# Relative-position terms near the diagonal: fp32 products over repeated tokens against bf16 products and a skewed scratch

### What does this kernel compute?

```python
rel = arange(t)[None, :] - arange(t)[:, None]
rel_pos = clip(rel + 64, 0, 127)
p2c_pos = clip(-rel + 64, 0, 127)
scores = einsum('bhqd,bhkd->bhqk', Q, K) * scale
pos_key = (rel_emb @ Wpk.T + bpk).reshape(128, 16, 8)
c2p = einsum('bhqd,shd->bhqs', Q, pos_key) * scale
c2p = take_along_axis(c2p, rel_pos, axis=-1)
pos_query = (rel_emb @ Wpq.T + bpq).reshape(128, 16, 8)
p2c = einsum('bhkd,shd->bhks', K, pos_query) * scale
p2c = swapaxes(take_along_axis(p2c, p2c_pos, axis=-1), -1, -2)
probs = softmax(scores + c2p + p2c, axis=-1)
ctx = einsum('bhqk,bhkd->bhqd', probs, V)
```

### What does the change do?

The position products now are taken unshifted, as bf16 products of the split operands (48 rows) with the split position table: `c2p` for four query tiles, or `p2c` for four key tiles, fill one bank of 4 x 128 columns. The table has its clamped end column subtracted, so that the rest can be zero. ScalarE copies a bank to `ext`, GpSimd widens it with 128 columns that repeat the end column, and SyncE writes it (1 KB per row and tile) to a scratch in HBM with rows of 384 words. It is read back with a row step of 383 words, which shifts each row by one: into `c_win` (queries on partitions) and `p_win` (keys on partitions). VectorE adds `c_win` to the window as it evicts it; `p_win` is transposed into the window's bank on TensorE, as `c2p` was before. The window's own product now has 57 rows instead of 48. These writes and reads stand ahead of the next head's loads in SyncE's queue. The order of the near and far units is new, GpSimd subtracts the row maxima of a head in the next head's pass, between its widenings, and the margins of the scratch are zeroed once in setup.

```diff
+            for i in range(NT):
+                for w, (a0, a1) in enumerate(((0, P - 1), (2 * P, PITCH))):
+                    store(scratch["skew"][w, i, :, a0:a1].rearrange("(a r) e -> r a e", a=1), zeros[:, :, 0:a1 - a0])
...
-        near = [[n] for n in range(N_C2P + N_WIN)]
-        near += [[BLANK, n, n + 1] for n in range(N_C2P + N_WIN, N_NEAR, 2)]
...
+        groups = [([0, 1], 3), ([2, 3], 4), ([4, 5], 4), ([6, 7], 20)]
+        first = N_TAB
+        groups += [([first, first + 1], 5), ([first + 2, first + 3], 5)]
+        strip = first + N_WIN
+        groups += [([BLANK, strip, strip + 1], 5), ([first + 4, first + 5], 5), ([first + 6, first + 7], 5),
+                   ([BLANK, strip + 2, strip + 3], 8)]
...
+            def skewed(w, group, rows, at):
+                first, last = rows
+                src = scratch["skew"][w, group * TG:(group + 1) * TG, first:last, :]
+                (tile, _), (row, _), (one, _) = src.ap
+                return bass.AP(src.tensor, src.offset + at, [[row - one, last - first], [tile, TG], [one, WIN]])
...
+                sp.dma_start(scratch["skew"][w, group * TG:(group + 1) * TG, :, lo:lo + 2 * P].rearrange("i r e -> r i e"),
+                             ext[:, slot, :, :]).then_inc(ext_out[slot], 16)
...
+                sp.dma_start(c_win[:, tiles, :], skewed(0, group, (0, P), P - 1)).then_inc(c_in[group], 16)
+                sp.dma_start(p_win[0:SPAN, tiles, :], skewed(1, group, (0, SPAN), P - 1 - SPAN)
+                             ).then_inc(p_in[group], 16)
+                sp.dma_start(p_win[SPAN:P, tiles, :], skewed(1, group, (SPAN, P), P - 1)).then_inc(p_in[group], 16)
...
+                    for u in range(N_TAB):
+                        write_skew(ha, u)
+                        if u % 2 and u > 1:
+                            read_skew(ha, u // 2 - 1)
+                    read_skew(ha, NT // TG - 1)
...
-                    nc.gpsimd.tensor_tensor(v, v, class_mask[:, None, :].to_broadcast([P, T // CL, CL]), ALU.mult
-                                            ).then_inc(tables_ok[w], 1)
+                nc.gpsimd.tensor_copy(ext[:, slot, :, at[1]:at[1] + P],
+                                      ext[:, slot, :, at[0]:at[0] + 1].to_broadcast([P, TG, P])).then_inc(ext_full, 1)
...
-                    for c in range(4):
-                        col = KEY0 + P * half - CL * (4 * qh + c)
-                        at = P // 2 * qh + CL * c
-                        last = nc.tensor.matmul(v[:, :, CL * c:CL * (c + 1)], tab[:, 0, col:col + P],
-                                                toks[:, :, at:at + CL], start=(c == 0), stop=True,
-                                                skip_group_check=True)
...
+                    for i in range(TG):
+                        t = group * TG + i
+                        last = nc.tensor.matmul(out[:, i * R:(i + 1) * R], (la if w else qa)[rows, pa, P * t:P * (t + 1)],
+                                                pos_tab[rows, pa, w, :], start=True, stop=True, skip_group_check=True)
...
-                    for c in range(4):
-                        col = QRY0 - CL * (4 * q + c)
-                        nc.tensor.matmul(v[:, :, CL * c:CL * (c + 1)], tab[:, 1, col:col + P],
-                                         strided(diag[:, 1, k0 + CL * c:k0 + CL * (c + 1)], P, end - first),
-                                         start=(c == 0), stop=False, skip_group_check=True)
...
-                        last = nc.tensor.matmul(v[:, i - first, :], c2p[keys, q // 2, i, :], ident[keys, keys],
+                        j, c = i + (-1, 0, 0, 1)[q], P if q < 2 else 0
+                        last = nc.tensor.matmul(v[:, i - first, :], p_win[keys, j, c:c + P], ident[keys, keys],
                                                 is_transpose=True, start=False, stop=True, skip_group_check=True)
...
+                        if n >= SLOTS_T or not (isinstance(ha, int) and ha == 0):
+                            act.wait_ge(ext_out[slot], (ha * N_TAB // SLOTS_T + n // SLOTS_T) * 16)
+                        nc.scalar.copy(ext[:, slot, :, at:at + P], bank(ha, pos).rearrange("p (i s) -> p i s", s=R)
+                                       ).then_inc(ext_kept, 1)
...
+                                nc.vector.tensor_tensor(kept, banked, c_win[:, first:end, SPAN * q:SPAN * (q + 1)], ALU.add
+                                                        ).then_inc(near_kept, 1)
```

More of the change, by code:

```diff
@@ L37 @@
 ROWS = ROW_M + 3
-CL = P // DK
 WIN = 2 * P
[L43 to L46, removed]
+PITCH = 3 * P
+SLOTS_T = 4
+TG = 4
 def near_far(i):
@@ L73 @@
 FU = 4
-N_C2P = 8
+N_TAB = 2 * NT // TG
 N_WIN = 8
 N_STRIP = 4
-N_NEAR = N_C2P + N_WIN + N_STRIP
-N_KEPT = N_WIN + N_STRIP
+N_NEAR = N_TAB + N_WIN + N_STRIP
 N_FAR = NT * FU
@@ L84 @@
 assert N_A % RING == 0
-FIRST_NEAR = 3
+TURNS = (4, 4, 5, 5, 7, 7, 9, 11, NT)
 FIRST_SHARE, LAST_SHARE = 1.8, 0.3
@@ L135, in setup_phase @@
             sem(n) for n in ("xn_ok", "hT_ok", "pos_ok", "su_q_ok", "su_k_ok", "ends_ok", "wog_ok", "v_ok", "mod_ok"))
-        ext_ok, q_parts, k_parts, k_left, aux_ok, aux_parts, stored = (
-            sem(n) for n in ("ext_ok", "q_parts", "k_parts", "k_left", "aux_ok", "aux_parts", "stored"))
+        pos_parts, q_parts, k_parts, k_left, aux_ok, aux_parts, stored = (
+            sem(n) for n in ("pos_parts", "q_parts", "k_parts", "k_left", "aux_ok", "aux_parts", "stored"))
         var_ok, rstd_ok = sem("var_ok"), sem("rstd_ok")
@@ L169, in _ @@
                 store(kr[:, ROW_M - ROW_QK + r, :], oz[:, 0, :])
[L170 to L174, removed]
+            zeros = zer[:].rearrange("p (a e) -> p a e", a=1)
+            for i in range(NT):
+                for w, (a0, a1) in enumerate(((0, P - 1), (2 * P, PITCH))):
+                    store(scratch["skew"][w, i, :, a0:a1].rearrange("(a r) e -> r a e", a=1), zeros[:, :, 0:a1 - a0])
+            for r in range(3):
+                sp.wait_ge(pos_parts, r + 1)
+                for w, order in enumerate((PART_B, PART_A)):
+                    for g in range(len(order)):
+                        if order[g] == r:
+                            store(scratch["pos"][:, g * DK:(g + 1) * DK, w, :], pos_part[:, r, w, :])
             for r in range(3):
@@ L346, in _ @@
             for w in range(2):
[L347 to L351, removed]
+                base = 0 if w == 0 else R - 1
+                ins = nc.vector.tensor_scalar(pos_diff[:, w, :], posT[:, w, :], posT[:, w, base:base + 1], None,
+                                              ALU.subtract)
                 for e in range(2):
@@ L509, in _, with write_skew, read_skew @@
         def _(sp):
-            def load_tables(h, w):
-                sp.dma_start(tab[:, w, :], shifted(scratch["ext"][w, bass.ds(h * DK, DK), :])).then_inc(tables_in[w], 16)
-                sp.dma_start(diag[:, w, :], repeated(scratch["qk"][w, bass.ds(h * DK, DK), :])).then_inc(tables_in[w], 16)
+            def skewed(w, group, rows, at):
[3 more added lines that the diff above has]
+                return bass.AP(src.tensor, src.offset + at, [[row - one, last - first], [tile, TG], [one, WIN]])
+            def write_skew(ha, u):
+                slot, (group, w) = u % SLOTS_T, divmod(u, 2)
+                lo = P - 1 if w == 0 else 0
+                sp.wait_ge(ext_full, ha * N_TAB + u + 1)
+                sp.dma_start(scratch["skew"][w, group * TG:(group + 1) * TG, :, lo:lo + 2 * P].rearrange("i r e -> r i e"),
+                             ext[:, slot, :, :]).then_inc(ext_out[slot], 16)
+            def read_skew(ha, group):
+                tiles = slice(group * TG, (group + 1) * TG)
+                for u in (2 * group, 2 * group + 1):
+                    sp.wait_ge(ext_out[u % SLOTS_T], (ha * N_TAB // SLOTS_T + u // SLOTS_T + 1) * 16)
+                sp.dma_start(c_win[:, tiles, :], skewed(0, group, (0, P), P - 1)).then_inc(c_in[group], 16)
+                sp.dma_start(p_win[0:SPAN, tiles, :], skewed(1, group, (0, SPAN), P - 1 - SPAN)
+                             ).then_inc(p_in[group], 16)
+                sp.dma_start(p_win[SPAN:P, tiles, :], skewed(1, group, (SPAN, P), P - 1)).then_inc(p_in[group], 16)
             def load_rows(dst, stack, h, rows, done):
@@ L527, in load_stacks_a @@
                 load_stacks(h, p, qa, la, ra, stack_a)
+                for base in (0, SPAN):
+                    sp.dma_start(pos_tab[base:base + ROW_QK, p, :, :],
+                                 scratch["pos"][bass.ds(h, 1)].rearrange("a r w s -> (a r) w s")).then_inc(stack_a[p], 16)
             for p in range(2):
                 sp.sem_inc(ctx_out[p], 16)
-            load_tables(0, 0)
             load_stacks_a(0, 0)
-            load_tables(0, 1)
             def run(ha, pa, hb, pb):
-                if ha is not None and not (isinstance(ha, int) and ha == H - 1):
+                if ha is not None:
                     if hb is not None:
                         sp.wait_ge(m_turned, ha)
```

(106 more changed lines are left out.)

78 lines of the change are left out of this document (36 added, 42 removed).

### Where does the old version spend its time?

How to read it: one execution, slowest core, us unless ns; L and a number is a source line. 1 busy time by engine, 2 the same in 40 slices (tenths; PEclk the granted TensorE clock), 3 DMA queues, 4 the chain that set the end, 5 groups by cost and what they waited for, 6 DMA issues and landing times. The chain is left out here.

```text
span 1958.0 us, 36940 instructions
## 1 busy us (share of the span) xinstructions
PE 1603.4 (82%) x12201; PEld 964.4 (49%) x12201; DVE 1203.9 (61%) x3463; ACT 1105.3 (56%) x2068; POOL 613.2 (31%) x532
## 2 busy tenths in 40 slices
PE   5389899899898998989989989988356666589996
PEld 3255445454454454544544545433134554457885
DVE  7285655556556546555555555651688988848884
ACT  1125555455455545545545555555058878837996
POOL 3244405415244052341540523422222222102111
PEclk9589999899999989989999999998568777789998
DMA  6833413315134132241331422200089999714543
GB/s 166 209 88 79 101 39 88 72 44 113 35 81 100 39 90 55 59 114 27 87 80 35 113 65 49 58 3 27 14 360 365 372 352 368 315 45 181 183 183 142
DMA packets 48361, 244.58 MB, mean 125 GB/s; under 512 B 12210, under 2 KB 20530, under 8 KB 35650
## 3 DMA queue, kind: packets, MB, share of 16 engines
q1 hardware_dynamic: 38978, 103.39, 22.6%
q0 software_dynamic: 9216, 138.94, 18.2%
HBM read 228.73 MB, written 13.17 MB: 124 GB/s over the span
## 5 line engine op out<-in xcount | busy, mean ns | idle before, releaser
L833 DVE TENSOR_REDUCE at_mx<-at_ring 128x1 f32<-128x416 f32 (+1 forms) x987 | 530.9, 589 | 239.3 <-PE at_ring L699 237.9
L788 ACT ACTIVATE at_prob<-at_scores 128x1024 f32<-128x1024 f32 x512 | 513.4, 1024 | 161.8 <-PE at_scores L733 158.7
L591 POOL TENSOR_TENSOR at_diag<-at_diag,at_class 128x2048 f32<-128x2048 f32 x32 | 144.7, 4522 | 743.4 <-DMA at_diag<-qk_scratch 743.4
L613 POOL TENSOR_SCALAR at_win<-at_win,at_mrow 128x384 f32<-128x384 f32 x256 | 312.6, 1245 | 46.9 <-DVE at_mrow L837 46.9
L830 DVE TENSOR_REDUCE at_mx<-at_win 128x7 f32<-128x448 f32 (+1 forms) x192 | 127.0, 666 | 267.9 <-ACT at_win L806 266.6
L1237 ACT ACTIVATE le_q_prod<-le_q_rows,le_q_hid 128x128 f32<-128x128 f32 x768 | 228.4, 388 | 93.1 <-DVE le_q_hid L1210 91.6
L759 PE MATMUL at_ctx<-at_prob,at_vh 128*32 128x512 f32 x2048 | 276.9, 614 | 2.1 <-ACT at_prob L788 0.4
L806 ACT COPY at_win<-at_ring 128x512 f32<-128x512 f32 (+1 forms) x185 | 105.0, 568 | 215.8 <-PE at_ring L683 181.3
L1206 DVE CUSTOM_DVE_ANT_0 le_q_prod<-le_q_rows,le_q_token 128x128 f32<-128x128 f32 x768 | 214.7, 350 | 19.5 <-DMA le_q_rows<-in_v_leaves,le_q_index 9.2
L1301 PE MATMUL le_q_ps<-ident,le_q_prod 128*128 128x128 f32 x768 | 132.8, 345 | 112.4 <-ACT le_q_prod L1237 112.1
L658 PE MATMUL at_ring<-at_diag,at_tab 128*128 128x128 f32 x992 | 162.8, 313 | 52.7 <-DMA at_ra<-k_right_stack 30.8
(11 more groups left out here) (232 smaller groups left out, 1992.7 us busy)
## 6 DMA issues: line engine op xcount, KB each, us to landing
at_diag<-qk_scratch SPq DMA_DIRECT2D x32, 1024.0 KB, 8.2
at_la<-k_left_stack SPq DMA_DIRECT2D x32, 240.0 KB
at_lb<-k_left_stack SPq DMA_DIRECT2D x32, 240.0 KB
at_qa<-q_stack SPq DMA_DIRECT2D x32, 228.0 KB
at_qb<-q_stack SPq DMA_DIRECT2D x32, 228.0 KB
at_ra<-k_left_stack SPq DMA_DIRECT2D x32, 192.0 KB
at_rb<-k_left_stack SPq DMA_DIRECT2D x32, 192.0 KB
at_tab<-ext_scratch SPq DMA_DIRECT2D x32, 184.0 KB, 3.9
```

The source lines that it names most:

```text
L591: nc.gpsimd.tensor_tensor(v, v, class_mask[:, None, :].to_broadcast([P, T // CL, CL]), ALU.mult).then_inc(tables_ok[w], 1)
L613: nc.gpsimd.tensor_scalar(near, near, mrow[:, pa, i:i + 1], None, ALU.subtract).then_inc(win_less, 1)
L788: nc.scalar.activation(prob[:, n % 4, :], scores[:, n % 2, :, :].rearrange("p b q -> p (b q)"), ACT.Exp, scale=SCALE).then_inc(exped, 1)
L833: nc.vector.reduce_max(mx[:, i, 6 + u:7 + u], bank(ha, pos)[:, 0:far_units(i)[u][0]], AX.X).then_inc(far_max, 1)
```

### What were the times without the change?

| what | value |
|---|---|
| time, median of 3 runs | 1954.65 us (1951.03 to 1957.49) |
| the profiled execution, its time and span | 1959.72 us, 1958.0 us |
| TensorE busy over the span | 1603.4 us (82%) |
| VectorE busy | 1203.9 us (61%) |
| ScalarE busy | 1105.3 us (56%) |
| GpSimd busy | 613.2 us (31%) |
| the heads' value copy on GpSimd, one per head | from 110.1 us to 1262.0 us, 16 of them |
| one head, (1262.0 - 110.1) / 15 | 76.8 us |
| HBM read and written | 228.73 MB, 13.17 MB |

### What was predicted before the run?

TensorE was taken to set the pace: a head falls from 76.8 to 64 us, 192 us over 15 heads, and the start gains 8 us, so 1955 - 192 - 8 = 1755 us, between 1695 and 1845 us.

### Faster or slower?

Faster: a run takes 2.9% less time than it did.

| | before | after |
|---|---|---|
| time, median | 1955.51 us (1951.03 to 1957.49, 4 runs) | 1893.78 us (1887.55 to 1914.39, 4 runs) |
| ratio to before | | 0.971, 95% interval 0.963 to 0.978 |
| profiled execution, time and span | 1959.72 us, 1958.0 us | 1890.62 us, 1888.9 us |
| one head, by VectorE's 16 reductions of the row maxima (15 intervals) | 78.1 us | 73.4 us |
| first of these reductions | 137.8 us | 142.9 us |

The kernel is 3% faster; the forecast was 10%. The span fell by 69.1 us: the 15 intervals between heads gave 70.4 us, the stretch behind the last one 3.8 us, and the first head ends its pass A 5.1 us later.

What follows compares the result with a forecast made beforehand.

Steps and rivals of the forecast that it cites:

- TensorE's busy time falls by 17 us per head: Attention stage: fp32 products out, bf16 products in, so TensorE falls by 17 us to about 52 us per head.
- The removal itself: Attention stage: dropping the fp32 products over repeated tokens frees TensorE 42.5 us in 160 us, 20.4 us per head.
- the new products: Attention stage: 32 bf16 products of 128 columns at 0.1 us each take TensorE 3.3 us per head.
- waits for the scratch and to VectorE together: Attention stage: TensorE waiting for windows and gaps from VectorE cost 4 us per head.
- Its place: Skew transfers: 8.4 MB must pass between first products and last windows, so TensorE was expected to wait for windows.
- The volume: DMA in the attention stage: a head moves about 11.5 MB instead of 5.5, taking 51 us at 225 GB/s.
- The forecast's way to a slower kernel: Scratch writes in 1 KB rows at about 100 GB/s: head 79 us, kernel near 1990 us; chance of slower 0.08.
- That it stays off the path: Attention stage: VectorE, with the window additions, stays under the 60 us of a head, but closer.
- The size: Window eviction: eight additions of about 0.7 us bring VectorE from 42.8 to 48 us per head.
- The start: Start of the first head: table masks go, setup gains 32 zero fills; 8 us better.
- the head from which the forecast began: Attention stage before the change: one head takes 76.8 us, with 7.5 us of gaps on TensorE.

### Why was the prediction wrong?

The direction was right and the size wrong: 1755 us was forecast, with a range of 1695 to 1845 us, and 1893.78 us measured.

**What made the kernel faster.** The fp32 products of the position terms are gone. They held TensorE, the engine that set the pace, for 19.7 us of each head, and the bf16 products in their place hold it 4.2 us. A head went from 78.1 to 73.4 us; the 15 intervals between heads lost 70.4 us together, and the span lost 69.1 us.

**The step that failed: TensorE's busy time falls by 17 us per head.** It fell by 8.7 us, from 71.1 to 62.4. The removal itself was sized well: 19.7 us measured against 20.4 forecast, 4.2 us for the new products against 3.3, so 15.5 us net. The rest, 6.8 us, is work that the diff leaves in place and that got slower: the products with the values went from 612 to 667 ns each, the far score products, in two groups of equal number, from 319 to 338 and from 325 to 377 ns. In the forecast every kept product kept its duration. The main cause of the miss is TensorE's granted clock, which fell from 0.97 to 0.87 when the fp32 products went.

**Why they got slower.** The granted clock over the heads fell from 0.97 to 0.87, that is from 4.7 to 19.1 us per head at 1.2 GHz and not 2.4. Wherever it stood at 1.00, eight products with the values took 1.06 to 1.07 us before the change and after it, and 1.93 to 1.94 us at 0.50, so the clock alone made these slower. The same holds for the far score products of 416 columns: 313 ns in the mean before and 309 ns after at 1.00, and 466 ns at 0.50. The other kept products weren't read apart. How much of the half clock is time of a head can be estimated from executions of one and the same kernel: the four of the changed kernel go from a span of 1885.8 us at a clock of 0.836 to 1912.7 us at 0.821. At half clock are 2 x (1 - clock) x span, 618.5 and 684.7 us, so 26.9 us of span stand beside 66.2 us at half clock, 0.41 to one. With the transfers through HBM left out the same reckoning gives 0.28 (1809.5 us at 0.849, 1829.6 us at 0.831). The 14.4 us more at half clock are then worth 4.0 to 5.9 us of each head. The heads of one execution give more: a line through their 15 lengths and times at half clock rises by 0.57 us per us before the change and 0.48 after it, so 6.9 to 8.2 us. Before the change the six heads without any half clock took 74.8 to 75.4 us, and one with 13.6 us of it took 84.1 us. These are estimates, since a wait can lengthen a head and stand beside a fall of the clock; the 6.8 us of longer busy time lie within their spread.

**Why the clock fell.** Because the fp32 products of 128 rows had held it up, and not because of waits alone. With the new transfers through HBM left out, and TensorE's idle time back to 7.4 us per head, the clock was still 0.89. With the new bf16 position products taken four times over it fell at the start of a head although TensorE had been busy 3.68 and 3.51 of 4 us; it fell so in all 15 heads, and a head took 77.0 us. With fp32 products of 128 rows put in the same place it stayed at 1.00 in the first 28 us of nine heads of 15 (seven before the change, none after it) with TensorE no busier, and the mean rose to 0.94; 10.7 us of useless work per head then made the kernel hardly slower, 1915.3 us, a ratio of 0.976 (0.969 to 0.983) against 0.971 (0.963 to 0.978). The Trainium skill, in "TensorE: Matmul & The Clock Gate", section "What's actually happening", says that the half rate is the default and that activity releases it, by how busy the engine has been. The traces agree on the two levels, with stretches at 0.50 and at 1.00. They differ where the profile's busy time is taken for that activity: at 3.51 of 4 us busy the clock fell with one kind of product and stayed with another. Here the measurement decides. Whether the number of rows, the fp32 type or both make the difference wasn't tried apart, and neither was the new order of the units, which the changed kernel and all runs on it share.

**The transfers.** The forecast gave 4 us per head to waits for the scratch and to VectorE together. TensorE's idle time grew by 4.0 us, and leaving the transfers out gave 4.9 us (68.5 against 73.4 us a head), 3.6 us of it idle time: this term was right. Its place was only half right: I expected TensorE to wait at the windows. It waits there 1.1 us per head, and ScalarE waits 6.0 us for buffers at the start. The two waits are one: with eight instead of four buffers between ScalarE and the writes ScalarE's wait was gone, TensorE's at the windows went from 16.0 to 43.7 us over the heads, and the kernel took 1917.8 us, no less than with four. The volume was right (11.5 MB per head forecast; 156 GB/s over 73.4 us is 11.4 MB), and 1 KB rows were no burden: 338 GB/s while the writes ran. The forecast's way to a slower kernel, writes at 100 GB/s, didn't come. Its sum was off too: it put 37 us for the 7.3 MB of reads and stacks, which at the forecast's own 225 GB/s take 32 us, and a head of 74 us wouldn't have made the kernel slower. The Trainium skill, in "DMA: Bandwidth & Descriptors", section "Anatomy of one DMA — SWDGE (gpsimd) path", puts most of the fixed time of a transfer that GpSimd issues into the receipt of its last byte, heaviest in HBM. Here SyncE issues them, and the trace shows only the whole: a 512 KB write takes 7.2 us from issue to landing in the median, and only then may its read begin. No run here shows what part of it is the receipt.

**VectorE.** That it stays off the path was right. With its eight additions per head left out it was busy 76.6 us less over the heads, the kernel took 1910.5 us and not less than 1893.78, and TensorE's idle time stayed (11.3 against 11.0 us per head). The size was right as well: VectorE's busy time rose by 5.6 us per head, as forecast.

**The start.** 8 us better was forecast, 5.1 us worse was measured: the first products begin earlier, at 88.0 us, but the first head's maxima come at 142.9 us instead of 137.8. From 88 us to there TensorE ran at clock 0.50 throughout, with a DMA share of 0.82; before the change, from 90 us to 137.8, they were 0.82 and 0.36. Which of the two sets it wasn't tried.

**What the miss adds up to, and what stays open.** The forecast's terms make a head of 63.7 us, rounded to 64, and 73.4 us were measured. Of these 9.7 us the slower kept products are 6.8 us, the removal 1.6 us (15.5 net and not 17.1), and the head from which the forecast began 1.3 us (76.8 us, where the maxima give 78.1); the idle time grew by 4.0 us as forecast and adds nothing. That this last term came out exact is partly luck: half clock also stretches or covers waits, and with the transfers left out the time at half clock fell from 19.1 to 15.1 us per head, so the terms of the transfers and of the clock overlap. Open is what in the fp32 products held the clock. Two slips of the forecast change no term: the tokens were laid out sixteen-fold and not eight-fold, and the products of 4.6 us have 112 columns, not 112 rows.

### What carries over to other kernels?

When a change takes heavy products off TensorE, the clock of what stays is not given: forecast it as a term of its own, from the stretches at 0.5 that the trace already shows and from what runs just before them. In this kernel of 15.5 us net that left TensorE per head, kept products that ran slower took 6.8 us back. A wait on a round through HBM has more than one place to stand in; with more buffers it moved from the writer to the reader, and whether an order that leaves more time between the two would remove it wasn't tried.

### What did the runs show that I had not expected?

- With TensorE busy 3.51 to 3.68 of 4 us, much of it in added bf16 products of 48 rows, the clock fell to 0.50, and it fell so at the start of all 15 heads. With it busy 3.36 to 3.56 of 4 us, a share of that in fp32 products of 128 rows, it stayed at 1.00, and at the start of nine heads of 15 it didn't fall.
- Heads of one execution differ with their clock: before the change those without a microsecond at half clock took 75 us, and one with 13.6 us took 84.1 us.
- 10.7 us of overwritten fp32 products per head lengthened a head by 1.3 us (73.4 to 74.7 us); 20.0 us of them in two places lengthened it by 10.1 us (to 83.5 us), for 0.01 more clock than the first place gave.
- Executions of one kernel differ by 27 us in span (1885.8 to 1912.7 us), and the granted clock differs along with it (0.836 to 0.821).
